# An image kernel with attention and a dynamic filter: attention shared with GpSimd, stores on SyncE, the filter's subtraction a group later

## The chip, the cores and the metric

The kernel runs on one core of one Trainium2 chip. A core has TensorE (matrix products into PSUM), VectorE, ScalarE, GpSimd (which works on SBUF), and SyncE, which issues transfers. Each engine runs its own instructions in order and waits for others through semaphores. The metric is the device time of one launch in microseconds; 32 images are worked through one after the other.

## The reference, cut to what matters

Two layers over x of shape (32, 64, 128, 128). The first:

```python
x_norm = _layernorm(x_nhwc, g1, b1)                      # over the 64 channels
Q = (x_flat @ Wq).reshape(B, H, W, nh, hd)...            # 8 heads of 8; K and V alike
scores = jnp.einsum('bnhwd,bmhwd->bnmhw', Q, K) / hd ** 0.5
attn = jax.nn.softmax(scores, axis=2)                    # over the heads m, pixel by pixel
a = jnp.einsum('bnmhw,bmhwd->bnhwd', attn, V)
y = relu(x_norm + a @ W_O)
y = relu(y @ ffn1_w.T + ffn1_b) @ ffn2_w.T + ffn2_b
out = relu(layernorm(y) + x)
```

So attention is between the eight heads of one pixel: 64 scores a pixel, each a sum of 8 products. The second layer normalises again, takes a Fourier transform over the image (magnitude and phase of 65 columns), and filters the spectrum with a filter that depends on it:

```python
filt = softmax(head(...), over the 9 taps)               # 3 x 3 taps for every place and channel
out = sum over the taps of (patches * filt)
```

Then come the inverse transform and a 3 x 3 convolution block with a squeeze-and-excite gate.

## The kernel before

Each image passes seven stages in order on all engines. Two are pipelines, in which a step works on several tiles at once.

**Attention** (functions `a_pe`, `a_act`, `a_dve`, `a_pool`). The image is cut into 16 tiles (NCH) of 512 columns (CH, four rows of 128 pixels, for two halves of the image). Step k works on tile k in `nx` (centring, variance, normalisation), k-1 in `qk` (keys and values L331, queries L337, product of queries and keys L537), k-2 in `sm` (sum over the head dimension L487, maximum L489, shift L491, exponential L443, sum and division L505 to L520, product with values L551), k-3 in `at` (values summed by 32 transposes L362, product with WO L397, residual L398, ReLU L469), k-4 in `ff` (L385, L458, L401, L472), k-5 in `rs` (L497, L500, L407) and k-6 in `nt` (second normalisation, L393, L466). Steps 0 to 7 are written out, 8 to 15 are a loop, 16 to 21 drain. The order within a step is each engine's list, written by hand; three variances share one bank of PSUM (L353, L377, L414), each followed by a logarithm and an exponential on ScalarE (L421, L423). The queries lie in PSUM, which GpSimd doesn't reach; PROD holds the 4096 products of queries and keys of a tile, and there is one of it.

**Filter** (`d_pe`, `d_dve`, `d_act`, `d_pool`). 65 groups (NF), one for each column of the spectrum. A group makes 9 taps of 128 logits in three banks of PSUM (L879, two sets of banks), takes the maximum over the taps (L908), subtracts it by three products with the negative identity (L897), makes the exponential of all 1152 on ScalarE (L944), multiplies it with the shifted windows on GpSimd (L956), sums it on VectorE (L915), sums the products over the taps by transposes on TensorE (L888, L891), and divides (L935, L937, L919). The logits, the maximum, the subtraction and the exponential of a group are all in the same step; on TensorE the transposes of the group three before it come between the logits and the subtraction. The exponentials lie in EE with the tap innermost, so that the sum reads neighbours:

```python
act.activation(EE[q % 2].rearrange("p (n b t) -> p b t n", b=3, t=3), logits(q), ACT.Exp)
e = EE[q % 2].rearrange("p (y i j) -> p i j y", i=3, j=3)
```

**The end of an image** (`f_act`, `f_sync`). TensorE projects into the output (L1127), VectorE adds it (L1246), ScalarE issues 16 stores (L1192), two for each pair of tiles, and SyncE loads the next image's x over each pair once its stores have landed (L1305). TensorE's first product of the next image (L346) waits for the first XFIRST = 2 pairs, the product at k = 4 for all others.

Of the kernel before, what the change touches and what calls it, by code (L numbers as in the profile page):

```python
# [20 lines left out]
P = 128  # L21
# [31 lines left out]
def build(nc, x, vec, tabs, wqkv, wo, f1t, f2, l1t, dwt, gct, head, head_b, w1t, d9, se1t, se2t, w2t, ones, out):  # L53
    n_img = x.shape[0]
    ctx = ExitStack()
    with ctx:
# [54 lines left out]
        PROD = part(RPC * 2 * 512)  # L111
        PV = [part(RPC * 2 * 512) for _ in range(2)]
# [80 lines left out]
        s_attn_projected = sem("s_attn_projected")  # L193
        s_ln1 = sem("s_ln1")
# [230 lines left out]
        def a_act(act, im, k, u, live):  # L425
            nx, qk, sm, at, ff, rs, nt = live
            if qk:
# [4 lines left out]
                for half in range(2):  # L432
                    act.wait_ge(s_kv_made, im * (NCH * 2) + 2 * c + half + 1)
                    act.activation(kv[:, 2 * half:2 * half + 2], bank(BANK_KV[half]).rearrange("p (r j c) -> p r j c", r=2, j=2),
                                   ACT.Copy).then_inc(s_kv_copied, 1)
            if nx:
# [30 lines left out]
            if at:  # L467
                act.wait_ge(s_attn_projected, im * NCH + k - 2)
# [10 lines left out]
        def a_dve(dve, im, k, u, live):  # L479
            nx, qk, sm, _, _, rs, nt = live  # L480
# [46 lines left out]
            if qk:  # L527
# [3 lines left out]
                if later(c):  # L531
                    dve.wait_ge(s_scores, im * NCH + c)
                q = bank(BANK_Q).rearrange("p (g n d) -> p g n d", g=2 * RPC, n=NH)
                kf = KV[(u - 1) % 4][:, 0:RPC * W].rearrange("p (g m d) -> p g m d", g=2 * RPC, m=NH)
                pr = PROD.rearrange("p (g n m d) -> p g n m d", g=2 * RPC, n=NH, m=NH)
                shape = [P, 2 * RPC, NH, NH, HD]
                dve.tensor_tensor(pr, q.unsqueeze(3).broadcast_to(shape),  # L537
                                  kf.unsqueeze(2).broadcast_to(shape), ALU.mult).then_inc(s_qk_products, 1)

        def a_pool(pool, im, k, u, live):  # L540
            if live[2]:
# [324 lines left out]
        def logits(q):  # L866
            return PS[:, 3 * (q % 2):3 * (q % 2) + 3, 0:3 * P].rearrange("p b (t n) -> p b t n", t=3)
# [3 lines left out]
        def d_pe(pe, im, b, u, full):  # L871
            if now := at(b, u, 1, full):
# [3 lines left out]
                if later(n, 2):  # L876
                    pe.wait_ge(s_filt_exp, im * NF + n - 1)
                for t in range(T9):
                    i = pe.matmul(bank(b0 + t // 3, P, (t % 3) * P), HWG[:, t * P:(t + 1) * P], LOCP[q],  # L879
                                  start=(t % 3 == 0), stop=(t % 3 == 2), skip_group_check=True)  # L880
                i.then_inc(s_filt_logits, 1)
            if old := at(b, u, 4, full):
# [10 lines left out]
            if now:  # L893
                pe.wait_ge(s_filt_max, im * NF + n + 1)
                mx = MXF[q % 2].unsqueeze(1).broadcast_to([P, 3, P])
                for j in range(3):
                    i = pe.matmul(bank(b0 + j, 3 * P), NEGI[:, :], mx, start=False, stop=True,  # L897
                                  skip_group_check=True)
                i.then_inc(s_filt_shifted, 1)

        def d_dve(dve, im, b, u, full):
            if now := at(b, u, 1, full):
                q, n = now
                dve.wait_ge(s_filt_logits, im * NF + n + 1)
                if later(n, 2):
                    dve.wait_ge(s_filt_shifted, im * NF + n - 1)
# [613 lines left out]
```

## Time and profile before

| | us |
|---|---|
| Median of 3 runs | 28533.01 |
| Lowest and highest run | 28512.22 to 28536.02 |
| The profiled execution, its own time | 28529.79 |
| Its span, first to last instruction | 28528.0 |
| TensorE busy (matmul) | 23256.8, 82% |
| VectorE busy | 19791.7, 69% |
| ScalarE busy | 17912.2, 63% |
| GpSimd busy | 14215.7, 50% |
| GpSimd's multiply in the filter (2080 of them) | 6798.3 |
| VectorE's product of queries and keys (512) | 2260.0 |

A profile row names the line of the kernel, the engine (PE is TensorE, PEld its weight loads, DVE VectorE, ACT ScalarE, POOL GpSimd, SP SyncE), the operation, what it writes and reads, and its time. The share of busy time is a mean over stages that are bound by different engines. Idle time in brackets tells which engine's instruction ended it. A matrix product of fp32 shows as two or more instructions.

### The profile page before, as it was taken

How to read it: one execution, taken by the hardware profiler on the slowest of the kernel's cores; microseconds unless marked ns; L12 is line 12 of the kernel's file. 1: busy time of each engine (PE TensorE's matmuls, PEld its weight loads, DVE VectorE, ACT ScalarE, POOL GpSimd, SP SyncE). 2: the span in 40 equal slices, each digit the busy share in tenths (PEclk: the TensorE clock that was granted, in tenths of full speed). 3: DMA queues.
4: the chain of work that ended last, by engine and by line, in shares of the span. 5: the costliest groups of instructions: out<-in, count | busy, mean ns of one | idle time of the engine just before them, and what ended most of it. 6: DMA issues, size and time to landing. Idle time of an engine off the chain costs nothing.

```text
span 28528.0 us, 401309 instructions
## 1 busy us (share of the span) xinstructions
PE 23256.8 (82%) x127364; PEld 17398.2 (61%) x127364; DVE 19791.7 (69%) x22029; ACT 17912.2 (63%) x27073; POOL 14215.7 (50%) x6609
## 2 busy tenths in 40 slices
PE   7888878878788887888878878788887887878888
PEld 5566665666656666566665666656666566665666
DVE  7666676666766667666676666766667666676666
ACT  6566665666656666566665666656666566665666
POOL 4455544455444554445544455444554445544455
PEclk9899998999989899898998999999899899999999
DMA  0101101011010110101101011010110101101011
GB/s 20 35 24 35 23 23 35 24 35 23 23 35 24 35 23 23 35 24 35 23 23 35 24 35 23 23 35 24 35 24 22 35 24 35 26 19 35 25 34 29
DMA packets 952914, 796.00 MB, mean 28 GB/s; under 512 B 70450, under 2 KB 861138, under 8 KB 951604
## 3 DMA queue, kind: packets, MB, share of 16 engines
q1 hardware_dynamic: 910708, 645.79, 10.6%
q10 hardware_dynamic: 40960, 134.25, 1.5%
q8 instruction: 702, 11.50, 0.2%
q14 instruction: 544, 4.46, 0.0%
HBM read 138.57 MB, written 134.22 MB: 10 GB/s over the span
## 4 chain that ended last, share of the span: by engine, by line
PE 47%; DVE 26%; ACT 11%; issue 5%; DMA 4%; SPq 3%; POOL 2%; ACTq 1%; DVEq 1%; POOLq 0%
DVE parts L908 10%; PE ps L879 8%; PE ps L897 6%; DMA arena<-arena 4%; DVE ps L487 3%; PE ps L1080 3%; DVE arena L537 3%; SPq L1290 2%; PE ps L331 2%; PE ps L362 2%; PE ps L591 2%; PE ps L993 2%; PE ps L995 2%; PE ps L1004 2%; PE ps L353 1%
## 5 line engine op out<-in xcount | busy, mean ns | idle before, releaser
L956 POOL TENSOR_TENSOR arena<-arena 128x1152 f32<-128x1152 f32 x2080 | 6798.3, 3274 | 729.0 <-ACT arena L944 657.8
L551 POOL TENSOR_TENSOR arena<-arena 128x1024 f32<-128x1024 f32 x2048 | 3972.8, 1974 | 5406.3 <-DVE arena L520 3697.4
L944 ACT ACTIVATE arena<-ps 128x1152 f32<-128x1152 f32 x2080 | 4800.8, 2308 | 1073.0 <-PE ps L897 1073.0
L1263 POOL TENSOR_TENSOR parts<-arena,vectors 64x520 fp32r<-64x520 f32 x2048 | 2919.6, 1426 | 4092.3 <-ACT parts L1141 4013.0
L908 DVE TENSOR_REDUCE parts<-ps 128x128 fp32r<-128x1152 f32 x2080 | 2824.1, 1358 | 1057.8 <-PE ps L879 1053.8
L915 DVE TENSOR_REDUCE arena<-arena 128x128 f32<-128x1152 f32 x2080 | 2813.7, 1353 | 303.3 <-ACT arena L944 269.2
L1080 PE MATMUL ps<-parts,w_conv 128*128 128x512 f32 x9216 | 2754.0, 444 | 10.4 <-DVE parts L1208 10.4
L879 PE MATMUL ps<-parts 128*128 128x128 f32 x18720 | 2503.5, 281 | 294.2 <-ACT parts L929 294.2
L879 PEld LDWEIGHTS ps<-parts 128*128 128x128 f32 x18720 | 2502.0, 201 | 370.1 <-ACT parts L929 296.9
L888 PE MATMUL ps<-tables,arena 128*128 128x128 f32 x18720 | 2473.8, 278 | 113.3 <-POOL arena L956 113.3
L897 PE MATMUL ps<-parts,neg_identity 128*128 128x384 f32 x6240 | 1716.8, 385 | 948.3 <-DVE parts L908 948.3
L1080 PEld LDWEIGHTS ps<-parts,w_conv 128*128 128x128 f32 x9216 | 1796.8, 195 | 804.6 <-issue 407.7
L487 DVE TENSOR_REDUCE ps<-arena 128x512 f32<-128x4096 f32 x512 | 2267.2, 4428 | 20.3
L537 DVE TENSOR_TENSOR arena<-ps,arena 128x4096 f32<-128x4096 f32 x512 | 2260.0, 4414 | 0.0
L362 PEld LDWEIGHTS ps<-tables,arena 128*128 128x128 f32 x16384 | 1846.6, 140 | 489.6 <-issue 481.9
L888 PEld LDWEIGHTS ps<-tables,arena 128*128 128x128 f32 x18720 | 2049.5, 143 | 129.5 <-POOL arena L956 128.4
L1199 DVE SCALAR_TENSOR_TENSOR arena<-arena,ps 128x512 f32<-128x512 f32 (+1 forms) x1024 | 704.7, 688 | 2034.7 <-ACT arena L1135 2034.7
L831 POOL TENSOR_TENSOR arena<-arena 128x416 f32<-128x416 f32 (+1 forms) x128 | 155.3, 1213 | 3923.6 <-ACT arena L773 3923.6
L362 PE MATMUL ps<-tables,arena 128*128 128x128 f32 x16384 | 1940.2, 273 | 0.0
L897 PEld LDWEIGHTS ps<-parts,neg_identity 128*128 128x128 f32 x6240 | 1030.9, 196 | 1429.9 <-DVE parts L908 1429.9
L1135 ACT ACTIVATE arena<-ps,vectors 128x512 f32<-128x512 f32 x1024 | 699.5, 683 | 1504.0 <-PE ps L1087 1500.8
L421 ACT ACTIVATE arena<-ps,vectors 128x512 f32<-128x512 f32 x1536 | 1056.3, 688 | 853.4 <-PE ps L377 330.3
(171 smaller groups left out, 47811.8 us busy)
## 6 DMA issues: line engine op xcount, KB each, us to landing
arena<-arena SPq DMA_DIRECT2D x2048, 128.0 KB, 2.5
x_chan<-x_dram SPq DMA_DIRECT2D x512, 256.0 KB, 5.6
out_dram<-x_chan ACTq DMA_DIRECT2D x512, 256.0 KB, 5.5
arena<-arena SPq DMA_DIRECT2D x384, 152.0 KB
arena<-arena SPq DMA_DIRECT2D x128, 384.0 KB, 8.6
arena<-arena SPq DMA_DIRECT2D x384, 108.0 KB, 2.7
arena<-arena SPq DMA_DIRECT2D x64, 512.0 KB, 5.2
arena<-arena SPq DMA_DIRECT2D x64, 480.0 KB, 7.3
```

Source lines behind the costliest of these rows:

```text
L362: i = pe.matmul(bank(BANK_SUM, W, r * W), pvv[:, r, m], IDN, start=(r == 0 and m == 0), stop=(r == RPC - 1 and m == NH - 1), is_transpose= ...
L487: dve.tensor_reduce(bank(BANK_SC), lay3(PROD, HD), X, ALU.add).then_inc(s_scores, 1)
L537: dve.tensor_tensor(pr, q.unsqueeze(3).broadcast_to(shape), kf.unsqueeze(2).broadcast_to(shape), ALU.mult).then_inc(s_qk_products, 1)
L551: pool.tensor_tensor(pv[:, r], pb[:, r].unsqueeze(4).broadcast_to(shape), v[:, r].unsqueeze(2).broadcast_to(shape), ALU.mult).then_inc(s_p ...
L879: i = pe.matmul(bank(b0 + t // 3, P, (t % 3) * P), HWG[:, t * P:(t + 1) * P], LOCP[q], start=(t % 3 == 0), stop=(t % 3 == 2), skip_group_c ...
L888: pe.matmul(bank(6 + qo % 2, P), PD[qo][:, t * P:(t + 1) * P], IDN, start=(t == 0), stop=False, is_transpose=True, skip_group_check=True)
L897: i = pe.matmul(bank(b0 + j, 3 * P), NEGI[:, :], mx, start=False, stop=True, skip_group_check=True)
L908: dve.tensor_reduce(MXF[q % 2], logits(q).rearrange("p b t n -> p n b t"), mybir.AxisListType.XY, ALU.max).then_inc(s_filt_max, 1)
L944: act.activation(EE[q % 2].rearrange("p (n b t) -> p b t n", b=3, t=3), logits(q), ACT.Exp).then_inc(s_filt_exp, 1)
L956: pool.tensor_tensor(d, e, win, ALU.mult).then_inc(s_filt_products, 1)
L1080: pe.matmul(bank(2 + mu % 4), CW1[:, t * P:(t + 1) * P], rows[:, t // 3:t // 3 + 4, t % 3:t % 3 + W], start=(t == 0), stop=False)
L1263: pool.tensor_tensor(lay3(XW2[mu % 2], XPW)[part_], x_rows, vec_of("unit")[part_].unsqueeze(2).broadcast_to([C, 4, XPW]), ALU.mult).then_i ...
```

## The change

Four edits, made together.

1. **Attention.** VectorE multiplies queries and keys for two of the four rows of a tile; GpSimd does the other two, in two instructions, ahead of its product with the values. ScalarE copies their queries from PSUM into a new tile QS first. The residual is no longer a product with the identity on TensorE: VectorE adds it in PSUM as the last operation of its step, and the ReLU waits for that. On ScalarE the exponential of the scores is moved ahead of the square of the next tile and of the third root.
2. **Stores.** SyncE issues the stores, with the reload of pair j-1 behind the store of pair j, and XFIRST is 1.
3. **Filter, order.** The subtraction and the exponential of a group come one step after its logits; on TensorE the subtraction stands before the transposes. GpSimd's multiply, the sum and the division follow with one step more of lag; the division is VectorE's first operation of a step. The loop drains one step longer.
4. **Filter, layout.** The nine taps lie in banks of 4, 4 and 1 (before 3, 3, 3), and each bank has its own exponential and its own release. EE has pairs of places innermost, taps outside them.

```diff
-        XFIRST = 2
+        XFIRST = 1
+        QK_POOL = 2
@@ a_pe
+                    pe.wait_ge(s_q_copied, im * NCH + c)
...
-                pe.matmul(bank(BANK_SUM), WO[:, :], OS, start=True, stop=False)
-                pe.matmul(bank(BANK_SUM), IDN, XN[(u - 3) % 4], start=False, stop=True).then_inc(s_attn_projected, 1)
+                pe.matmul(bank(BANK_SUM), WO[:, :], OS, start=True, stop=True).then_inc(s_attn_projected, 1)
@@ a_act
+            if qk:
+                act.wait_ge(s_q_made, im * NCH + c + 1)
+                if later(c):
+                    act.wait_ge(s_qk_pool, im * (NCH * QK_POOL) + QK_POOL * c)
+                act.activation(QS, bank(BANK_Q, QK_POOL * W, QK_DVE * W), ACT.Copy).then_inc(s_q_copied, 1)
+            if sm:
+                act.wait_ge(s_scores_shifted, im * NCH + k - 1)
+                act.activation(bank(BANK_SC), bank(BANK_SC), ACT.Exp, scale=HD ** -0.5).then_inc(s_score_exp, 1)
...
-            if sm:
-                act.wait_ge(s_scores_shifted, im * NCH + k - 1)
-                act.activation(bank(BANK_SC), bank(BANK_SC), ACT.Exp, scale=HD ** -0.5).then_inc(s_score_exp, 1)
...
-                act.wait_ge(s_attn_projected, im * NCH + k - 2)
+                act.wait_ge(s_attn_residual, im * NCH + k - 2)
@@ a_dve
                 dve.wait_ge(s_qk_products, im * NCH + c + 1)
+                dve.wait_ge(s_qk_pool, im * (NCH * QK_POOL) + QK_POOL * (c + 1))
...
+                shape = [P, 2 * QK_DVE, NH, NH, HD]
...
+            if at:
+                dve.wait_ge(s_attn_projected, im * NCH + c + 1)
+                dve.tensor_tensor(bank(BANK_SUM), bank(BANK_SUM), XN[(u - 3) % 4], ALU.add).then_inc(s_attn_residual, 1)
@@ a_pool
+            if live[1]:
+                pool.wait_ge(s_q_copied, im * NCH + c + 1)
+                pool.wait_ge(s_kv_copied, im * (NCH * 2) + 2 * (c + 1))
+                if later(c):
+                    pool.wait_ge(s_scores, im * NCH + c)
+                for r in range(QK_POOL):
+                    pool.tensor_tensor(pr[:, QK_DVE + r], qs[:, r].unsqueeze(3).broadcast_to(shape),
+                                       kf[:, QK_DVE + r].unsqueeze(2).broadcast_to(shape), ALU.mult).then_inc(s_qk_pool, 1)
@@ d_pe: logits of the step's group bank by bank, then
+            if prev := at(b, u, 2, full):
+                pe.wait_ge(s_filt_max, im * NF + n + 1)
+                for j, (_, n_taps) in enumerate(BANKED):
+                    pe.matmul(bank(3 * (q % 2) + j, n_taps * P), NEGI[:, :], mx, start=False, stop=True,
+                              skip_group_check=True).then_inc(s_filt_shifted, 1)
@@ d_dve: division (lag 5), maximum (lag 1), sum (lag 3)
+                dve.tensor_reduce(DEN[q].rearrange("p (y i) -> p y i", i=2),
+                                  EE[q % 2].rearrange("p (y t i) -> p y i t", t=T9, i=2), X, ALU.add)
@@ d_act
+                e = EE[q % 2].rearrange("p (y t i) -> p t y i", t=T9, i=2)
+                for j, (t0, n_taps) in enumerate(BANKED):
+                    act.wait_ge(s_filt_shifted, (im * NF + n) * NB + j + 1)
+                    act.activation(e[:, t0:t0 + n_taps], l[:, t0:t0 + n_taps], ACT.Exp).then_inc(s_filt_exp, 1)
@@ d_pool
+                e = EE[q % 2].rearrange("p (y i j b) -> p i j y b", i=3, j=3, b=2)
+                d = PD[q].rearrange("p (i j y b) -> p i j y b", i=3, j=3, b=2)
+                win = bass.AP(win.tensor, win.offset, [list(win.ap[0]), [1, 3], [MPW, 3], [2, H // 2], [1, 2]])
@@ f_act: the 16 stores go; f_sync
+            store(0)
+            for j in range(1, NCH // 2):
+                store(j)
+                if more:
+                    refill(j - 1)
             if more:
+                refill(NCH // 2 - 1)
```

## Rows read from the trace of the kernel before

**Rows 1.** Busy time by window; columns are length, PE, PEld, DVE, ACT, POOL, clock, DMA.
```profile
8955.00:9235.00 280.00, 241.43 (x1100) 150.24 (x1098) 234.32 (x175) 187.64 (x298) 124.19 (x64) 0.97 0.00 1
9353.00:9583.00 230.00, 195.37 (x1430) 177.32 (x1430) 188.83 (x195) 188.46 (x261) 212.38 (x65) 0.96 0.01 3
9109.50:9170.98 61.48, 59.29 (x281) 38.13 (x280) 58.37 (x44) 47.03 (x77) 30.87 (x17) 1.00 0.00 0
9400.00:9550.00 150.00, 131.06 (x999) 118.47 (x998) 131.27 (x137) 130.90 (x181) 147.91 (x46) 1.00 0.00 0
```

**Rows 2.** Timeline, one step of attention's loop; columns are start, duration, engine, line.
```profile
9132.46 1.02 PE L377 MATMUL ps<-arena,tables 128*128 128x512 f32 x2
...
9134.24 0.63 ACT L423 ACTIVATE arena<-arena 128x512 f32<-128x512 f32 x1
...
9135.80 4.41 DVE L537 TENSOR_TENSOR arena<-ps,arena 128x4096 f32<-128x4096 f32 x1
9135.87 0.71 ACT L455 ACTIVATE arena<-arena,vectors 128x512 f32<-128x512 f32 x1
...
9137.12 1.02 PE L397 MATMUL ps<-arena,w_o 128*128 128x512 f32 x2
...
9137.98 1.02 PE L398 MATMUL ps<-arena,tables 128*128 128x512 f32 x2
...
9139.90 0.69 ACT L472 ACTIVATE arena<-ps,vectors 128x512 f32<-128x512 f32 x1 [0.26 <-PE ps L401]
...
9140.64 1.12 PE L414 MATMUL ps<-arena,tables 128*128 128x512 f32 x2
...
9147.84 1.02 PE L377 MATMUL ps<-arena,tables 128*128 128x512 f32 x2
```

**Rows 3.** Timeline of VectorE in an early step of attention (k = 3).
```profile
9867.46 4.43 DVE L487 TENSOR_REDUCE ps<-arena 128x512 f32<-128x4096 f32 x1
...
9872.65 0.70 DVE L491 TENSOR_TENSOR ps<-ps,arena 128x512 f32<-128x512 f32 x1
...
9876.02 0.74 DVE L525 SCALAR_TENSOR_TENSOR arena<-ps,vectors,arena 128x512 f32<-128x512 f32 x1
...
9881.13 4.43 DVE L487 TENSOR_REDUCE ps<-arena 128x512 f32<-128x4096 f32 x1
```

**Rows 4.** Groups by line, shapes apart; the first and last show min/median/max.
```profile
L956 POOL TENSOR_TENSOR arena<-arena x62: 3200/3274/3305, 9375.1 to 9577.7; 128x1152 f32<-128x1152 f32 x62
...
L551 POOL TENSOR_TENSOR arena<-arena 128x1024 f32<-128x1024 f32 x2048 | 3972.8, 1974 | 5406.3 <-DVE arena L520 3697.4 <-PE ps L362 1708.9
L944 ACT ACTIVATE arena<-ps 128x1152 f32<-128x1152 f32 x2080 | 4800.8, 2308 | 1073.0 <-PE ps L897 1073.0
L434 ACT ACTIVATE arena<-ps 128x512 f32<-128x512 f32 x1024 | 563.4, 588 | 312.1 <-PE ps L331 311.2
L621 ACT ACTIVATE arena<-ps 128x198 f32<-128x198 f32 x704 | 211.8, 361 | 337.2 <-PE ps L591 337.2
L908 DVE TENSOR_REDUCE parts<-ps 128x128 fp32r<-128x1152 f32 x2080 | 2824.1, 1358 | 1057.8 <-PE ps L879 1053.8
L915 DVE TENSOR_REDUCE arena<-arena 128x128 f32<-128x1152 f32 x2080 | 2813.7, 1353 | 303.3 <-ACT arena L944 269.2
L1042 DVE SCALAR_TENSOR_TENSOR arena<-arena 128x520 f32<-128x520 f32 x256 | 286.1, 1118 | 27.3 <-ACT arena L1013 27.3
...
L831 POOL TENSOR_TENSOR arena<-arena x128: 1062/1229/1335, 416.3 to 28033.8; 128x416 f32<-128x416 f32 x96, 128x448 f32<-128x448 f32 x32
```

**Rows 5.** Timeline at the seam between two images, by engine.
```profile
9809.80 18.14 ACTq L1192 DMA_DIRECT2D out_dram<-x_chan  x16
9833.36 0.60 ACT L438 ACTIVATE arena<-ps 128x512 f32<-128x512 f32 x1 [28.74 <-issue]
...
9805.15 16.62 PE L1127 MATMUL ps<-arena 128*64 128x512 f32 x64 [0.83 <-DVE arena L1241]
9825.14 2.07 PE L346 MATMUL ps<-x_chan,tables 128*128 128x512 f32 x2 [3.36 <-DMA x_chan<-x_dram]
```

More of the change, by code:

```diff
@@ L111, in build @@
         PROD = part(RPC * 2 * 512)
+        QS = part(2 * W)
         PV = [part(RPC * 2 * 512) for _ in range(2)]
@@ L479, in a_dve @@
         def a_dve(dve, im, k, u, live):
-            nx, qk, sm, _, _, rs, nt = live
+            nx, qk, sm, at, _, rs, nt = live
             sc = lay3(bank(BANK_SC), NH)
@@ L866, in logits @@
         def logits(q):
-            return PS[:, 3 * (q % 2):3 * (q % 2) + 3, 0:3 * P].rearrange("p b (t n) -> p b t n", t=3)
+            return PS[:, 3 * (q % 2):3 * (q % 2) + 3, :].rearrange("p b n -> p (b n)")[:, 0:T9 * P]
+        BANKED = [(t0, min(4, T9 - t0)) for t0 in range(0, T9, 4)]
+        NB = len(BANKED)
         head_in = LOC.rearrange("p (q k y) -> p k q y", q=NQ, y=QY)
@@ L875, in d_pe @@
                 pe.wait_ge(s_head_in_part1, im * NF + n + 1)
[L876 to L880, printed above, removed]
-                i.then_inc(s_filt_logits, 1)
+                for j, (t0, n_taps) in enumerate(BANKED):
+                    if later(n, 2):
+                        pe.wait_ge(s_filt_exp, (im * NF + n - 2) * NB + j + 1)
+                    for t in range(n_taps):
+                        i = pe.matmul(bank(b0 + j, P, t * P), HWG[:, (t0 + t) * P:(t0 + t + 1) * P], LOCP[q],
+                                      start=(t == 0), stop=(t == n_taps - 1), skip_group_check=True)
+                i.then_inc(s_filt_logits, 1)
+            if prev := at(b, u, 2, full):
+                q, n = prev
+                pe.wait_ge(s_filt_max, im * NF + n + 1)
+                for j, (_, n_taps) in enumerate(BANKED):
+                    mx = MXF[q % 2].unsqueeze(1).broadcast_to([P, n_taps, P])
+                    pe.matmul(bank(3 * (q % 2) + j, n_taps * P), NEGI[:, :], mx, start=False, stop=True,
+                              skip_group_check=True).then_inc(s_filt_shifted, 1)
             if old := at(b, u, 4, full):
@@ L892, in d_pe @@
                           is_transpose=True, skip_group_check=True).then_inc(s_filt_weighted, 1)
[L893 to L899, printed above, removed]
-        def d_dve(dve, im, b, u, full):
+        def d_dve(dve, im, b, u, full):
+            if old := at(b, u, 5, full):
+                q, n = old
+                dve.wait_ge(s_filt_sum_inv, im * NF + n + 1)
+                dve.tensor_tensor(FMP[:, bass.ds(n * P, P)], bank(6 + q % 2, P), RDN[q % 2],
+                                  ALU.mult).then_inc(s_filtered, 1)
             if now := at(b, u, 1, full):
@@ L929, in d_act @@
                 act.activation(lay3(LOCP[q], QY), head_in[:, bass.ds(n, 1)].squeeze(1), ACT.Copy).then_inc(s_head_in_part1, 1)
-            if old := at(b, u, 4, full):
+            if old := at(b, u, 5, full):
                 q, n = old
@@ L964, in filter_loop @@
                     stage(eng, im, b, u, True)
-            for u in range(NF % DU + 4):
+            for u in range(NF % DU + 5):
                 stage(eng, im, NF // DU, u, False)
@@ L1186, in f_act @@
             act.activation(SM[:, 4:5], bank(6, 1, 8), ACT.Relu, bias=vec_of("se2b3")).then_inc(s_se2_relu, 1)
-            for j in range(NCH // 2):
-                act.wait_ge(s_out_ready, im * NCH + 2 * j + 2)
-                cols = slice(j * 2 * CH, (j + 1) * 2 * CH)
-                for h in range(2):
-                    act.dma_start(halves(out)[bass.ds(im, 1), h, :, cols].squeeze(0),
-                                  XC[h * C:(h + 1) * C, cols]).then_inc(s_written[j], 16)
         def f_dve(dve, im):
@@ L1291, in f_sync, with store, refill @@
                                          lay3(XNE[u % 2][h * C:(h + 1) * C], W)).then_inc(s_rows_moved[u], 16)
+            def store(j):
+                sp.wait_ge(s_out_ready, im * NCH + 2 * j + 2)
+                cols = slice(j * 2 * CH, (j + 1) * 2 * CH)
+                for h in range(2):
+                    sp.dma_start(halves(out)[bass.ds(im, 1), h, :, cols].squeeze(0),
+                                 XC[h * C:(h + 1) * C, cols]).then_inc(s_written[j], 16)
+            def refill(j):
+                sp.wait_ge(s_written[j], (im + 1) * 32)
+                x_load(sp, im + 1, j, 0 if j < XFIRST else 1)
+            store(0)
[3 more added lines that the diff above has]
+                    refill(j - 1)
             if more:
-                for j in range(NCH // 2):
-                    sp.wait_ge(s_written[j], (im + 1) * 32)
-                    x_load(sp, im + 1, j, 0 if j < XFIRST else 1)
+                refill(NCH // 2 - 1)
         def halves(a):
```

58 lines of the change are left out of this document (29 added, 29 removed).

## The prediction

> **What bounds the kernel now.** I read the stretches first, cut at one image of the middle (all 32 take about 891 us). The reader is to see two long pipelines that hold 510 of these 891 us: attention with 280 us and the filter with 230 us [rows 1]. The other stages are not edited. The change touches a third place, the seam between two images, where the output is stored and the next image is loaded.
>
> In the attention's loop TensorE is busy 59.29 and VectorE 58.37 of 61.48 us, four steps of 15.37: 14.8 and 14.6 us a step. ScalarE has 11.8, GpSimd 7.7 [rows 1]. So neither of the two full engines alone sets the 15.37. The timeline of one step shows what does: TensorE's variance product (9132.46) releases ScalarE's logarithm, whose exponential starts at 9134.24; three more ScalarE operations in order end with the one at 9135.87; that releases the transposes and the product with WO (9137.12), the residual's product (9137.98) and one more, which releases ScalarE's square (9139.90), and that TensorE at 9140.64, which comes round to the same variance product at 9147.84: 15.38 us [rows 2]. This ring of TensorE and ScalarE is the bound; VectorE is next. In the early steps, where the later parts of the pipeline are not live, VectorE is the bound: reduction to reduction is 13.67 us [rows 3].
>
> In the filter GpSimd is busy 147.9 of 150 us [rows 1]: 61 intervals of its multiply fill 202.6 us, 3.32 us each, of which 3.274 are the instruction [rows 4]. VectorE, ScalarE and TensorE have 131 of 150, 2.9 us a group [rows 1]. So the filter gets faster only if that multiply does, and then by 0.3 to 0.4 us at most before VectorE stops it.
>
> At the seam ScalarE issues 16 stores in 18.14 us and starts its first square of the next image at 9833.36, although TensorE's product for it began at 9825.14 and took 2.07 us [rows 5].
>
> **Attention, part by part.** VectorE's product of queries and keys loses two of four rows: 4.41 to about 2.25 us by its own row [rows 2], and takes on the residual's addition, 0.70 us by the row of the scores' shift, which also adds a tile of SBUF to 512 elements in PSUM [rows 3]. TensorE drops one product: 9137.98 minus 9137.12, 0.86 us. ScalarE adds a copy of 256 elements, about 0.38 by the 0.588 of 512 [rows 4]. GpSimd adds two multiplies of 1024: 1.97 each by its row [rows 4]; that row has one operand that stands still over the inner 8 elements, so up to 2.35 is possible. I take 2.1, which makes GpSimd 7.7 + 4.2 = 11.9 us a step, hidden: the new multiply can start when the reduction has read the products (4.4 us into the step) and ScalarE has copied the queries (about 5.5), ends near 9.7, and the value products start near 10.0 as now; they end 2.9 us into the next step, TensorE wants them at 6.7.
>
> The ring changes in one link. Product with WO to the square's product was 9140.64 - 9137.12 = 3.52 us. Without the residual's product it would be 0.86 less. But the ReLU now waits for VectorE, which waits for the product: 1.06 (its end) + 0.74 (addition) + 0.50 (ReLU, to the square's start) + 0.74 (square, to TensorE) = 3.04 us. VectorE must be there in time: the exponential ends 2.41 us after the variance product's start, its scaling takes 0.74 [rows 3] and the halved product 2.28, 5.4 in all; the product with WO ends after 5.7, so it waits for TensorE. The ring is 15.38 - 0.48 = 14.90 us: the step is 0.5 us shorter though VectorE and TensorE lose 1.5 and 0.86. Eight steps in the loop: 3.9 us an image; three draining steps with the same link: 1.4.
>
> Early steps, VectorE-bound: the first product is 2.2 us shorter, before anything else waits. In the following ones the halving gives 2.16 and the residual takes 0.68. But ScalarE now makes the scores' exponential (ready 6.5 us after the reduction's start: the shift at 5.19, its 0.70, and 0.6 for 512 elements) ahead of the square of the next tile, which moves the root behind it: 6.5 + 0.5 + 1.0 (TensorE) + 0.7 + 0.7 = 9.5 us where VectorE's scaling starts at 8.56 now [rows 3]. So 12.4 us for the step without the residual, 13.1 with it, 13.7 once the square's product precedes, against 13.6 to 14.4 now: 3.2 us over k = 2 to 7. Sum of attention: 2.2 + 3.2 + 3.9 + 1.4 = 10.7 us an image.
>
> **Filter.** What hangs on access patterns I bound by rows. GpSimd now reads the exponentials with 36 bytes between elements: 2.84 ns an element, against 1.93 where inner elements adjoin [rows 4]. The change puts pairs side by side. Ends: 3.27 us if pairs help nothing, 2.22 by the other row. The window it multiplies with also gets split in pairs, one tap in three of them misaligned, so I take 2.6. ScalarE writes the exponentials at 36 bytes: 2.31 us for 1152, 2.0 ns an element, against 1.15 for 512 adjoining; ScalarE's copy of 198, which writes runs of three, takes 0.361, hardly above the fixed part that the 512 imply [rows 4]. In three parts of 512, 512 and 128 it is 0.59 + 0.59 + 0.28 less overlaps, 1.4 us if pairs are like runs of three, 2.5 if like single elements; I take 1.5. With the 0.75 of its three small operations ScalarE needs 2.3 to 3.3 a group. VectorE's sum now reads at steps of 8 bytes: 1.353 if that costs nothing, and by the row where it writes 520 elements far apart (1.118 us, 2.1 ns an element) up to 2.3 [rows 4]; I take 1.36, as the maximum reads PSUM at steps of 512 bytes in 1.358 [rows 4]. VectorE's group is then 1.42 + 1.27 + 0.28 = 2.97 us. TensorE no longer stops for the maximum between its 9 transposes and the subtraction: its issue is 0.96 + 1.0 + 0.1 + 0.6 = 2.7. So VectorE bounds, at 3.00: 0.32 us less in each of 61 intervals, 19.5 us. At the head, where TensorE runs at its low clock and each group waits for product, maximum and subtraction in a row (4.6 us apart), the later subtraction brings the fourth multiply 2.4 us forward; the shorter last multiply gives 0.7. Sum: 22.6 us an image. Deferral itself adds no time at the tail, as the last group has the same operations in a row.
>
> The Trainium skill ("GPSIMD Engine Reference", Performance pitfalls for Q7 kernels) says that reads with over 8 bytes between elements cost about 2.9 cycles instead of 1.9. The trace agrees in direction, and by it the multiply would be 2.1 us, with no change to the sum, as VectorE bounds either way. A rule of "SBUF — State Buffer" (Specifications) asks two hits in each 16-byte line for full bandwidth: by it neither the pairs nor the 8-byte steps pay, which no row of before shows.
>
> **Seam.** The stores move to SyncE, two ahead of each reload. Each takes about 0.6 to 0.8 us to issue, so the 32 take some 22 us, about as the 16 reloads do now. ScalarE comes to its square free. TensorE's first product then waits for its own last projection (9805.15 + 16.62 = 9821.77) and for one chunk of x instead of two; that chunk's load is issued at about 9814 as now and lands some 5.5 us later, 9819.5. So product at 9821.8, square at 9823.9, where it is 9833.36 now: 9.4 us, 31 times. The other seven chunks are wanted at k = 2, about 9846, and should be there by 9840.
>
> **Sum.** The profiled execution took 28529.8 (its span is 28528.0), the median of the three runs is 28533. 32 x (10.7 + 22.6) + 31 x 9.4 = 1066 + 291 = 1357 us. Forecast: 28530 - 1357, about 27,170 us.
>
> **Rivals.**
> 1. The filter stays where it is: pairs don't help GpSimd (3.27 us), or don't help ScalarE (3.3 us a group). For it: its inner runs are two elements only. Against: the run-of-three row. The filter then gives 3 us, the time is 28530 - 32 x 13.7 - 291 = 27,800.
> 2. Attention gives nothing: GpSimd's multiplies are slowed by VectorE (its addition of 416 elements varies from 1.062 to 1.335 us [rows 4] while VectorE works on SBUF), so the reduction waits for them, or the residual's handover costs 0.5 us more than my 1.06 and 0.74. Then 27,510. The Trainium skill speaks against the move here ("GPSIMD Engine Reference", When to use GPSIMD and Key points: elementwise work belongs on VectorE, and the two contend for SBUF).
> 3. Slower than before: VectorE's sum at 8-byte steps costs what its far-apart writes do. One mechanism, one place: at 2.3 us the group is 1.42 + 2.22 + 0.28 = 3.92, 0.60 more than now, 36.6 an image in place of a gain of 19.5; with head and tail it is 28530 + 32 x (36.6 - 10.7 - 3.1) - 291 = 28,970. It decides from a group of 3.70 on (0.375 x 61 x 32 = 732 us, which attention, head and seam give), a sum of 2.07 us.
> 4. The reloads come late at k = 2, or the seam stays as it is: 291 less, 27,460.
>
> **How the numbers follow.** Forecast 0.52, rival 1 0.18, rival 2 0.11, rival 4 0.09, rival 3 0.10. The forecast's own range is 26,980 to 27,380 (GpSimd and ScalarE under VectorE, attention's ring 14.6 to 15.1). The range for 8 in 10 takes in rivals 1, 2 and 4: 26,950 to 27,900. A measurement of this kernel tells 0.2% (57 us) from no change; only rival 3 and mixtures near it end there or beyond: faster 0.88, same 0.02, slower 0.10.
>
> **What would show it.** In the profile after: the multiply of 1152 at 2.2 to 2.9 us and GpSimd no longer full in the filter; the exponential's parts at 0.55 to 0.6 and 0.3 us; the sum at 1.35; VectorE busy all but a few per cent of the filter, groups 3.0 us apart; the attention's loop at 14.9 with the residual's addition waiting for TensorE; ScalarE's first square 2.1 us after TensorE's first product. Wrong would be: any of the three access patterns at its dear end, or a reduction that idles for GpSimd.

## The result, and the profile after

The kernel takes 26,643.9 us after the change (26,631.1 to 26,662.6) against 28,526.8 before; the ratio is 0.9341, interval [0.9325, 0.9357]. That is faster, as forecast, but by 1883 us where 1357 were forecast, and 26,644 lies below the range. The profiled execution's span is 26,634.2 us.

Three windows of after, in the columns of [rows 1]: one image's attention, the filter, and the filter's steady part.

```profile
9188.00:9474.00 286.00, 242.42 (x1088) 152.72 (x1088) 211.25 (x192) 193.04 (x320) 198.36 (x96) 0.93 0.06 18
8758.00:8952.00 194.00, 183.72 (x1432) 175.76 (x1432) 182.27 (x201) 136.47 (x398) 176.14 (x65) 0.95 0.02 4
8790.00:8930.00 140.00, 140.00 (x1135) 135.21 (x1133) 140.00 (x155) 102.89 (x311) 139.29 (x52) 1.00 0.00 0
```

The filter fell from 235.2 us an image (first logits product 9353.65 to the first product of the next stage 9588.86) to 193.2 (8758.4 to 8951.6): 42.0 us, where 22.6 were forecast. In its steady part VectorE and TensorE show no idle time and GpSimd 0.7 us of 140, where VectorE had 131.27 of 150 [rows 1]. The groups of the page, to be laid beside [rows 4]:

```profile
L993 POOL TENSOR_TENSOR arena<-arena 128x1152 f32<-128x1152 f32 x2080 | 5635.1, 2743 | 554.4 <-ACT arena L981 527.2
...
L569 POOL TENSOR_TENSOR arena<-arena 128x1024 f32<-128x1024 f32 x1024 | 2397.0, 2363 | 2382.7 <-ACT arena L447 2122.4
L981 ACT ACTIVATE arena<-ps 128x512 f32<-128x512 f32 (+1 forms) x6240 | 2773.6, 527 | 1644.7 <-DVE arena L953 1273.2
L947 DVE TENSOR_REDUCE parts<-ps 128x128 fp32r<-128x1152 f32 x2080 | 2842.5, 1367 | 376.4 <-PE ps L913 373.1
...
L953 DVE TENSOR_REDUCE arena<-arena 128x128 f32<-128x1152 f32 x2080 | 2835.6, 1363 | 1.0
```

The multiply is 2.743 us (3.274 before), the three parts of the exponential 1.33 together (2.308), the sum at steps of 8 bytes 1.363 (1.353). None of the three came out at its dear end: the exponential and the sum are cheap, the multiply lies about halfway between its bounds. The timeline of two groups in the middle of the filter after (start, duration) shows how they follow each other:

```profile
8848.63 0.75 PE L921 MATMUL ps<-parts,neg_identity 128*128 128x512 f32 x3
...
8849.33 0.28 DVE L939 TENSOR_TENSOR arena<-ps,arena 128x128 f32 x1
8849.51 1.33 ACT L981 ACTIVATE arena<-ps 128x512 f32<-128x512 f32 x3 [0.70 <-DVE arena L953]
8849.53 1.35 DVE L947 TENSOR_REDUCE parts<-ps 128x128 fp32r<-128x1152 f32 x1
...
8850.23 1.28 PE L913 MATMUL ps<-parts 128*128 128x128 f32 x9
...
8850.79 1.35 DVE L953 TENSOR_REDUCE arena<-arena 128x128 f32<-128x1152 f32 x1
...
8852.05 0.28 DVE L939 TENSOR_TENSOR arena<-ps,arena 128x128 f32 x1
...
8852.25 1.35 DVE L947 TENSOR_REDUCE parts<-ps 128x128 fp32r<-128x1152 f32 x1
```

VectorE goes L947, L953, L939 at 0, 1.26, 2.52 and again at 2.72 us: instructions of 1.35, 1.35 and 0.28 us, 2.98 in sum, follow each other every 2.72 us, because each starts 0.08 or 0.09 us before the record of the one ahead ends. The logits' product (8850.23) starts while the exponential (8849.51, three parts) still runs: it has its first bank already.

Attention's loop and the seam, from timelines of after, to be laid beside [rows 2] and [rows 5]:

```profile
9307.34 4.42 DVE L500 TENSOR_REDUCE ps<-arena 128x512 f32<-128x4096 f32 x1
9322.22 4.42 DVE L500 TENSOR_REDUCE ps<-arena 128x512 f32<-128x4096 f32 x1
...
9335.43 1.02 PE L404 MATMUL ps<-arena,w_o 128*128 128x512 f32 x2
...
9336.49 0.70 DVE L555 TENSOR_TENSOR ps<-ps,arena 128x512 f32<-128x512 f32 x1 [0.33 <-PE ps L404]
```
```profile
9188.13 2.07 PE L353 MATMUL ps<-x_chan,tables 128*128 128x512 f32 x2 [2.37 <-issue]
...
9190.24 0.60 ACT L453 ACTIVATE arena<-ps 128x512 f32<-128x512 f32 x1 [20.66 <-PE ps L353]
```

The loop's step is 14.88 us (15.38 before; 14.90 forecast), and the residual waits 0.33 us for TensorE, as forecast. Projection's start to ScalarE's first square fell from 28.2 us (9805.15 to 9833.36) to 20.1: 8.1 us. First square to first reduction gave 2.1 us, first to last reduction 5.5 (221.3 to 215.8), and the drain (last reduction to the first product of the next stage, L591 before) 0.25 in the image compared, 49.96 to 49.71. That makes 7.8 us for attention and, with the filter's 42.0 and the seam's 8.1, 57.9 of the 59.2 us by which an image got shorter (1893.8 us of span over 32). But that image of before is not typical. Before, the drain varies between 50.0 and 52.9 us from image to image, 51.6 on the mean of the last 31 images; after, it is 49.5 to 50.1, 49.9 on the mean. Over all these images attention gave 2.0 us up to the first reduction, 5.7 between the reductions and 1.7 in the drain: 9.4 us.

### The profile page after: what moved, and what is told of

It reads as the page before. It is cut to its first block, busy times and chain, and to the rows that moved or that the text cites. A ratio compares the mean times of both kernels' runs of the same rounds, so it can differ in the third digit from the quotient of the medians.

```text
span 26634.2 us, 417659 instructions
## 1 busy us (share of the span) xinstructions
PE 22485.3 (84%) x126340; PEld 17192.7 (65%) x126340; DVE 18672.2 (70%) x22541; ACT 16109.8 (60%) x31745; POOL 15424.3 (58%) x7633
## 4 chain that ended last, share of the span: by engine, by line
PE 39%; DVE 23%; ACT 15%; issue 10%; DMA 5%; SPq 4%; DVEq 2%; POOL 2%; ACTq 0%; POOLq 0%
DVE arena L953 5%; DVE parts L947 5%; DMA arena<-arena 4%; PE ps L369 3%; PE ps L337 3%; SPq L1320 3%; PE ps L1117 3%; PE ps L384 2%; DVE ps L500 2%; PE ps L420 2%; PE ps L621 2%; PE ps L1030 2%; PE ps L1032 2%; PE ps L1164 2%; ACT arena L427 2%
## 5 line engine op out<-in xcount | busy, mean ns | idle before, releaser
L993 POOL TENSOR_TENSOR arena<-arena 128x1152 f32<-128x1152 f32 x2080 | 5635.1, 2743 | 554.4 <-ACT arena L981 527.2
L581 POOL TENSOR_TENSOR arena<-arena 128x1024 f32<-128x1024 f32 x2048 | 3972.2, 1975 | 144.0 <-DVE arena L533 144.0
L569 POOL TENSOR_TENSOR arena<-arena 128x1024 f32<-128x1024 f32 x1024 | 2397.0, 2363 | 2382.7 <-ACT arena L447 2122.4
L981 ACT ACTIVATE arena<-ps 128x512 f32<-128x512 f32 (+1 forms) x6240 | 2773.6, 527 | 1644.7 <-DVE arena L953 1273.2
L947 DVE TENSOR_REDUCE parts<-ps 128x128 fp32r<-128x1152 f32 x2080 | 2842.5, 1367 | 376.4 <-PE ps L913 373.1
L913 PE MATMUL ps<-parts 128*128 128x128 f32 x18720 | 2765.3, 293 | 311.6 <-ACT parts L963 298.4
L953 DVE TENSOR_REDUCE arena<-arena 128x128 f32<-128x1152 f32 x2080 | 2835.6, 1363 | 1.0
L500 DVE TENSOR_REDUCE ps<-arena 128x512 f32<-128x4096 f32 x512 | 2262.8, 4419 | 6.7 <-issue 0.3
L921 PE MATMUL ps<-parts,neg_identity 128*128 128x512 f32 (+1 forms) x6240 | 1600.2, 365 | 14.3 <-DVE parts L947 14.3
L1238 DVE TENSOR_TENSOR parts<-arena,parts 64x780 fp32r<-64x780 f32 x1024 | 1019.6, 996 | 787.3 <-ACT parts L1178 775.3
```

The source lines that it names most:

```text
L500: dve.tensor_reduce(bank(BANK_SC), lay3(PROD, HD), X, ALU.add).then_inc(s_scores, 1)
L569: pool.tensor_tensor(pr[:, QK_DVE + r], qs[:, r].unsqueeze(3).broadcast_to(shape), kf[:, QK_DVE + r].unsqueeze(2).broadcast_to(shape), ALU ...
L581: pool.tensor_tensor(pv[:, r], pb[:, r].unsqueeze(4).broadcast_to(shape), v[:, r].unsqueeze(2).broadcast_to(shape), ALU.mult).then_inc(s_p ...
L913: i = pe.matmul(bank(b0 + j, P, t * P), HWG[:, (t0 + t) * P:(t0 + t + 1) * P], LOCP[q], start=(t == 0), stop=(t == n_taps - 1), skip_group ...
L947: dve.tensor_reduce(MXF[q % 2], logits(q).rearrange("p (t n) -> p n t", t=T9), X, ALU.max).then_inc(s_filt_max, 1)
L953: dve.tensor_reduce(DEN[q].rearrange("p (y i) -> p y i", i=2), EE[q % 2].rearrange("p (y t i) -> p y i t", t=T9, i=2), X, ALU.add).then_in ...
```

## Experiments

Ratios are to the kernel before, run beside each; "after" is 0.9341.

**The three places one by one (e1, e2, e3).** Each applies only the hunks of its place to before; e1 keeps XFIRST = 2, e2 takes 1.

> Only the edits in attention, on the kernel before; the loads wait for two pairs as before. Theory (the three places add up, each worth what its stretch lost in the trace: 7.8 us an image here): loop steps 14.88 us apart, 28,530 - 32 x 7.8, about 28,280. Rival (the places help each other, for instance through TensorE's clock or the seam): above 28,380. My prediction had 10.7 us an image here, 28,190.

> Only the stores on SyncE and one pair of x instead of two for the first product, on the kernel before. Theory: ScalarE's first square comes 8.1 us earlier after the first projection (28.2 to 20.1 us), 31 times: about 28,280. Rival (the gain needs the other edits): under 150 us, above 28,380.

> Only the filter's edits, order and layout, on the kernel before. Theory: groups 2.74 us apart instead of 3.32, the filter 42 us shorter an image: 28,530 - 1,344, about 27,190. Rival (part of the 42 us comes from outside the filter, such as the clock or where tiles lie): above 27,350, groups above 2.8.

e1: 28,208.7 us, ratio 0.9890 [0.9873, 0.9906], 315 us less. e2: 28,279.9, 0.9915 [0.9899, 0.9932], 244 less. e3: 27,202.9, 0.9539 [0.9523, 0.9555], 1320 less. The sum, 1879 us, is the whole change's 1883, so the places don't act on each other by more than the runs can tell (each ratio's interval is about 47 us to either side). e1's 315 us are 9.8 an image: the 7.8 that its expectation took from one image fell short, and the mean of 9.4 fits. Against the forecast's terms: attention 342 forecast, 315 found; seam 291 and 244; filter 723 and 1320. The miss is the filter's.

**The filter's access patterns alone (e4).** Before's order and its single exponential; only the layout of the exponentials changes.

```
-  EE.rearrange("p (n b t) -> p b t n")
+  EE.rearrange("p (y b t i) -> p b t y i"), i = 2
-  window [[1, 3], [MPW, 3], [1, H]]
+  window [[1, 3], [MPW, 3], [2, H // 2], [1, 2]]
```

> Only the filter's layout on the kernel before: exponentials as pairs, GpSimd, ScalarE and VectorE read and write them so; one exponential over 3, 3 and 3 taps, subtraction and exponential in the step of the logits as before. Theory 1 (behind GpSimd stood a ring of TensorE and VectorE of nearly the same length: product, maximum 1.24 us after its start, subtraction 1.42 after that, next product 0.62 after that; 3.2 to 3.28 us): GpSimd's multiply 2.74 us, groups still 3.2 apart, about 28,250 to 28,450. Rival (GpSimd alone was the bound, as the prediction said): groups fall to VectorE's or GpSimd's 2.75 to 3.0 us, 27,300 to 27,800.

Measured 28,524.0 us, 1.0001 [0.9991, 1.001]: nothing, although the multiply fell to 2.732 us and the exponential to 1.253. The timeline of TensorE and VectorE in e4's filter shows what kept the pace:

```profile
9450.15 1.12 PE L879 MATMUL ps<-parts 128*128 128x128 f32 x9
...
9451.39 1.36 DVE L908 TENSOR_REDUCE parts<-ps 128x128 fp32r<-128x1152 f32 x1 [0.47 <-PE ps L879]
...
9452.81 0.79 PE L897 MATMUL ps<-parts,neg_identity 128*128 128x384 f32 x3 [0.42 <-DVE parts L908]
9453.49 1.22 PE L879 MATMUL ps<-parts 128*128 128x128 f32 x9
```

Logits' product, 1.24 us, maximum, 1.42, subtraction of the maximum, 0.68, next logits: 3.34 us in this turn, and 3.31 on the mean of the last 60 intervals of the multiply (9382.31 to 9581.18). The same ring is in before (1.24, 1.42 and 0.62 us at 9452.32, 9453.56, 9454.98, 9455.60). There it is as long as GpSimd's 3.27 us and stands hidden behind it. The subtraction a group later cuts it. The mean interval of the multiply over all images is 3.32 us in both kernels, so this ring alone holds the whole pace of before.

**The order alone (e5), and after with one exponential (e6).** e5 has the new order with before's layout, three banks of three taps and one exponential. e6 is after, its exponential in one instruction of 1152, so that product, sum and next logits wait for all of it:

```
-  for j, (t0, n_taps) in enumerate(BANKED):
-      act.wait_ge(s_filt_shifted, (im * NF + n) * NB + j + 1)
-      act.activation(e[:, t0:t0 + n_taps], ...)
+  act.wait_ge(s_filt_shifted, (im * NF + n + 1) * NB)
+  act.activation(e, l, ACT.Exp)
```

> Only the filter's order (subtraction and exponential a step later, before the transposes, multiply, sum and division with it) on the kernel before; banks of 3, 3 and 3 taps, one exponential, exponentials single as before. Theory 1 (two bounds of nearly one length, GpSimd's 3.27 us and the ring through the maximum; either edit alone leaves the other): GpSimd's multiply stays 3.27, groups 3.3 apart, only head and tail gain: 28,350 to 28,520. Rival (the order was the whole gain, GpSimd was never the bound): groups under 3.1, 27,900 or less.

> The changed kernel with one exponential of 1152 instead of three by bank. Theory (three parts cost ScalarE nothing that matters, and early release of banks isn't needed, since ScalarE is idle a quarter of the filter): exponential about 1.3 us, the logits wait for it to its end; groups 2.75 to 2.85 us, 26,640 to 26,900. Rival (release by bank carries part of the 42 us): groups 2.9 or more, 26,950 or above.

e5: 31,016.9 us, 1.0870 [1.0852, 1.0888]: 2486 us slower than before, outside what any theory said. e6: 27,840.4, 0.9760 [0.9743, 0.9776], 1196 us more than after; the theory that the split is a small matter fell. One timeline of each, e5 first:

```profile
9405.38 2.26 ACT L948 ACTIVATE arena<-ps 128x1152 f32<-128x1152 f32 x1 [1.41 <-PE ps L891]
...
9407.69 1.22 PE L883 MATMUL ps<-parts 128*128 128x128 f32 x9 [1.39 <-ACT arena L948]
...
9408.75 0.74 PE L891 MATMUL ps<-parts,neg_identity 128*128 128x384 f32 x3
...
9409.66 2.26 ACT L948 ACTIVATE arena<-ps 128x1152 f32<-128x1152 f32 x1 [1.41 <-PE ps L891]
```
```profile
9182.39 1.25 ACT L980 ACTIVATE arena<-ps 128x1152 f32<-128x1152 f32 x1 [1.41 <-PE ps L921]
...
9183.70 1.22 PE L913 MATMUL ps<-parts 128*128 128x128 f32 x9 [0.45 <-ACT arena L980]
...
9184.75 0.75 PE L921 MATMUL ps<-parts,neg_identity 128*128 128x512 f32 x3
...
9185.67 1.25 ACT L980 ACTIVATE arena<-ps 128x1152 f32<-128x1152 f32 x1 [1.34 <-PE ps L921]
```

The later subtraction breaks one ring and makes another. The logits' product takes the banks that the exponential reads, and the subtraction stands behind that product in TensorE's order: exponential, logits, subtraction, next exponential. In e5 it is 2.31 + 1.06 + 0.91 = 4.28 us, in e6 1.31 + 1.05 + 0.92 = 3.28. The difference, 1.00 us, is that of the exponentials, 2.26 against 1.25.

In e5 the ring is not all. TensorE waits in it, and its granted clock changes between its two levels all through the filter (0.86 on the mean of a stretch of 100 us, 1.00 in before and after). The nine transposes of a group take 1.14 us at 2.4 GHz and 2.12 at 1.2 GHz:

```profile
10200.00:10300.00 100.00, 75.03 (x481) 68.07 (x480) 63.82 (x66) 62.13 (x88) 70.77 (x23) 0.86 0.00 0
```
```profile
9400.72 2.12 PE L899 MATMUL ps<-tables,arena 128*128 128x128 f32 x9
...
9405.04 1.14 PE L899 MATMUL ps<-tables,arena 128*128 128x128 f32 x9
```

One group in seven takes over 5 us, most of it at the lower level. In the image shown the 61 intervals fill 276.6 us, 4.53 each, where 4.28 would make 261. So of e5's 2486 us the ring's own length makes about 1870 ((4.28 - 3.32) x 61 x 32) and the lower clock about 500; the filter's head makes most of the rest.

Release bank by bank lets the product start behind the first part, and only then do the groups come at 2.72. So the three edits of the filter are one: layout alone gives nothing, order alone costs 2486 us, both without the parts give about a tenth of what e3 gave (e6 is 1196 us above after, e3 1320 below before). Order and parts without the layout were not run; GpSimd's multiply of 3.27 us would stand there, so I expect little from it, but that is argued. Nor was the subtraction tried ahead of the logits' product in TensorE's order, which would also cut the second ring.

**What stands at 2.72 (e7, e8, e9), and whether a pair's place matters (e10).** From after: GpSimd's product over six of nine taps (e7), VectorE's sum over six (e8), both (e9), and the window of one column for all three (e10). All four leave a part of the filter out or read wrong pixels, so they tell times only.

```
e7, e9:  window [[1, 2], [MPW, 3], [2, H // 2], [1, 2]], d[:, 0:2], e[:, 0:2]
e8, e9:  EE.rearrange("p (y t i) -> p y i t")[:, :, :, 0:6]
e10:     window [[0, 3], [MPW, 3], [2, H // 2], [1, 2]]
```

> The kernel after with GpSimd's product over six of the nine window taps (two of the three columns i); the products of the third column are left at what an earlier phase wrote, so part of the filter is not computed. The multiply should fall from 2.74 us to about 6/9 of it, 1.8 us. Theory 1 (GpSimd at 2.735 us and VectorE at 2.72 us a group are level, TensorE stands behind them at 2.63): the groups stay at 2.72 us, so at most 0.015 us x 62 x 32 = 30 us less, 26,600 to 26,640 us. Rival (GpSimd alone sets the pace, VectorE's three instructions fit because they only wait for it): groups at 2.63 us or less, about 200 us less, 26,440 us or below.

> The kernel after with VectorE's sum of the exponentials over six of the nine taps (banks 0 and 1), so the divisors are wrong by the third bank; the sum falls from 1.35 us to about 0.9 us. Theory 1: GpSimd's 2.735 us still holds the groups, no change that the times can tell, 26,640 us. Rival (VectorE alone sets the pace, GpSimd's 2.74 us would overlap): groups near 2.63 us, about 200 us less, 26,440 us.

> Both cuts together: GpSimd's product over six taps and VectorE's sum over six taps. Theory 1: TensorE is next, groups at 2.62 to 2.63 us as at the filter's start (8776.20, 8778.82, 8781.45), so 0.1 us x 62 x 32 = 200 us less, about 26,440 us. Rival (a ring through the exponential's parts, logits and subtraction stands at 2.7 us whatever GpSimd and VectorE do): groups stay at 2.7 us or more, 26,600 us or above.

> The kernel after with GpSimd reading the window of column 0 for all three columns i (wrong pixels for two of the three), so that every pair of window values begins on an even element. What it tells is the duration of the multiply: if pairs that begin on an odd element cost, it falls below 2.74 us (by a tenth or more); the rival is that only the number of pairs counts, and it stays at 2.74 us. The time stays within 30 us of 26,640 us in both, since VectorE's 2.72 us stands right behind.

e7: 26,632.9 us, 0.9336 [0.9321, 0.9352]. e8: 26,612.5, 0.9330 [0.9314, 0.9346]. e9: 26,430.6, 0.9264 [0.9249, 0.9280], 213 us less than after. Either engine relieved alone gives 11 and 31 us, which the runs don't tell from nothing; both give 213. The windows say which engine is full, e7 first, then e8, in the columns of [rows 1]:

```profile
8790.00:8930.00 140.00, 140.00 (x1134) 135.48 (x1133) 140.00 (x156) 102.34 (x307) 97.64 (x52) 1.00 0.00 0
8790.00:8930.00 140.00, 136.65 (x1116) 128.59 (x1115) 127.68 (x156) 102.18 (x306) 140.00 (x53) 1.00 0.00 0
```

With GpSimd light VectorE stays full and the groups come every 2.72 us on the mean of all images. With VectorE light GpSimd is full, and they come every 2.69. So VectorE holds the pace, GpSimd stands 0.03 us behind it, and TensorE is next: its subtractions in e9's timeline come every 2.63 to 2.64 us. That TensorE shows 140.00 of 140 in after and in e7 does not make it the bound, since e9 runs the same products faster.

```profile
8847.16 0.75 PE L921 MATMUL ps<-parts,neg_identity 128*128 128x512 f32 x3
...
8849.79 0.75 PE L921 MATMUL ps<-parts,neg_identity 128*128 128x512 f32 x3
...
8852.43 0.75 PE L921 MATMUL ps<-parts,neg_identity 128*128 128x512 f32 x3
```

e10 took 26,651.2 us in one run; its multiply is 2.749 us where after's is 2.743. Where a pair begins costs nothing that these durations show.

**Attention and the seam (e11 to e14).** All from after. e11 moves the scores' exponential on ScalarE behind the square of the next tile; e12 puts it behind the third root too, as before; e13 gives the residual back to TensorE; e14 sets XFIRST = 2.

```
 e11, a_act
-if sm: exponential of the scores
 if nx: square of the next tile
+if sm: exponential of the scores
 if nt: third root
 e13, a_pe
-pe.matmul(bank(BANK_SUM), WO, OS, start=True, stop=True)
+pe.matmul(bank(BANK_SUM), WO, OS, start=True, stop=False)
+pe.matmul(bank(BANK_SUM), IDN, XN[(u - 3) % 4], start=False, stop=True)
```

> The kernel after with ScalarE's exponential of the scores moved behind the square of the next tile (still ahead of the third root). Theory (in the early steps the square waits for the exponential, and the first root is late for VectorE's scaling by it): the scaling no longer waits 2.01 us at k = 2 and 0.96 us at k = 3, some of it at the next steps too, so 3 to 4 us an image less, 26,520 to 26,550 us. Rival (the square is late for another reason, the copies of keys and values): no change, 26,640 us.

> The kernel after with the exponential of the scores where it stood before: behind the square and behind the third root, ahead of the first. Up to k = 5 no third root is live, so there it is the order of e11. Theory (the loop's ring of TensorE, VectorE and ScalarE goes past the scores' exponential): loop steps stay at 14.88 us, the time is that of e11, 26,520 to 26,550 us. Rival (in the loop the exponential behind the root makes VectorE late for the halved product and so for the residual): loop steps of 15.0 us or more, 8 of them an image, and the time within 40 us of 26,640 us or above.

> The kernel after with the attention's residual added by TensorE's identity product again, ReLU behind it. Theory (the ring read from before: this link was 3.52 us and became 3.04): loop steps go from 14.88 to 15.36 us, eight or nine of them and three draining steps, 5 us an image, less what VectorE gets back in the early steps (its addition of 0.70 us leaves k = 3 to 7, up to 3 us): 26,700 to 26,800 us. Rival (GpSimd's share of the keys' product made the loop shorter, not the residual): loop steps stay at 14.9 us or fall, and the time is 26,640 us or less.

> The kernel after with the wait of the next image's first product for two pairs of tiles instead of one, as before the change. The second pair's reload is issued 3.0 us behind the first's (9180.88 against 9177.86). Theory A (the 2.37 us at the seam are the landing of the first reload): the first product comes 3 us later, 31 times, 26,730 us. Theory B (something else holds TensorE until 9188.1, and the second pair has landed by then or just behind): at most 1 us a seam, 26,640 to 26,670 us.

e11: 26,544.9 us (26,525.3 to 26,551.2), 0.9306 [0.9293, 0.9318]: 99 us under after, with no overlap of the runs, and the best kernel here. e12: 26,545.3, 0.9307 [0.9294, 0.9319]; its loop steps are 14.88 us. VectorE's scaling by the first root at k = 2, after first, then e11:

```profile
9219.25 0.75 DVE L538 SCALAR_TENSOR_TENSOR arena<-ps,vectors,arena 128x512 f32<-128x512 f32 x1 [2.01 <-ACT arena L429]
```
```profile
9166.35 4.43 DVE L500 TENSOR_REDUCE ps<-arena 128x512 f32<-128x4096 f32 x1
...
9174.81 0.74 DVE L538 SCALAR_TENSOR_TENSOR arena<-ps,vectors,arena 128x512 f32<-128x512 f32 x1
...
9177.78 4.43 DVE L500 TENSOR_REDUCE ps<-arena 128x512 f32<-128x4096 f32 x1
```

The wait of 2.01 us is gone; the step is 11.43 us (13.53 after), and first to last reduction 212.4 (215.8): 3.4 us an image, 110 us by one image's trace, 99 by the runs.

e13: 26,823.3 us, 0.9404 [0.9391, 0.9417], 179 us more than after, 23 above the range given. Reductions in its loop:

```profile
9357.06 4.43 DVE L501 TENSOR_REDUCE ps<-arena 128x512 f32<-128x4096 f32 x1
9372.44 4.43 DVE L501 TENSOR_REDUCE ps<-arena 128x512 f32<-128x4096 f32 x1
9387.81 4.43 DVE L501 TENSOR_REDUCE ps<-arena 128x512 f32<-128x4096 f32 x1
```

15.37 us a step: the ring of before is back to a hundredth, with GpSimd still doing its share of the products. The last eight steps cost 3.1 us, the drain 2.2 in the image compared and 2.9 on the mean of the last 31, and the early steps give 1.6 back. With the mean that is 4.4 of the 5.6 us an image that the runs show, and I have not located the rest. GpSimd's share of the products was not run alone. If the pieces add, it is worth about 235 us: e1's 315, plus the 99 that the exponential's place costs (e12), less the 179 of the residual.

e14: 26,655.7 us, 0.9344 [0.9332, 0.9357], 12 us more than after. The first product of the next image starts at 9187.88 there, 3.05 us idle, though it waits for the second pair:

```profile
9181.01 1.59 SPq L1348 DMA_DIRECT2D x_chan<-x_dram  x2
...
9187.88 1.12 PE L353 MATMUL ps<-x_chan,tables 128*128 128x512 f32 x2 [3.05 <-issue]
```

The second pair is loaded 3.0 us behind the first; a wait for the landing would have cost 93 us over 31 images. So the landing of the first reload is not what TensorE waits for. What it is I have not shown. It also means that XFIRST = 1 is worth 12 us at most, and the seam's 244 come from moving the stores off ScalarE.

## Why the forecast missed

**The step that failed** is "VectorE's group is then 1.42 + 1.27 + 0.28 = 2.97 us ... So VectorE bounds, at 3.00". VectorE does bound, level with GpSimd (e7 to e9), but at 2.72. The 1.42 was a distance from start to start in before, in which the sum waited for the exponential; the pace of the pair without a wait is 1.26 [timeline of after]. The 0.28 was a duration, of which the next instruction overlaps 0.08, and 2.97 was taken as 3.00. The 61 intervals of 2.72 (168.80 us for the last 62 multiplies) gave 36.5 us an image where 19.5 were forecast: 17.0 us, 544 us over 32 images, about the whole miss of 526.

**The smaller terms** nearly cancel. The filter's head gave 5.0 us an image (first logits to fourth multiply, 21.5 to 16.5) where 2.4 were forecast. Attention gave 9.4 for 10.7 on the mean of the images. The first product gave 2.0 (2.2 forecast), the steps from k = 2 to 7 1.1 (3.2), the later ones 4.6 (3.9) and the drain 1.7 (1.4), so the miss is in the early steps (k = 2 13.53 us in the image shown, not 12.4). e11 shows the cause: the scores' exponential ahead of the square. I had put that delay in as "9.5 us where VectorE's scaling starts"; at k = 3 it is 9.6, but at k = 2 it started 10.55 us behind the reduction (9208.70), because TensorE's product there took 2.07 us, not the 1.0 of my sum: it ran at the lower of its two clocks (1.13 us at k = 3). The seam gave 8.1 for 9.4. My "product at 9821.8", right behind the last projection, took the 3.36 us wait [rows 5] for the load's; 2.37 of it is still there.

**A reading that was wrong without showing in the sum:** "the filter gets faster only if that multiply does". The multiply was half of the bound. Behind it, at the same 3.28 us, lay the ring of logits, maximum and subtraction, and e4 shows a faster multiply worth nothing alone. I also priced the split exponential by its length alone (1.5 us, 1.33 measured) and the later subtraction as free, and saw neither the ring that it breaks nor the one of 3.28 us that it makes unless the banks are released one by one. The forecast of a gain in the filter held because the change has all three parts. Neither ring was in the prediction, so that the gain came at all was luck as far as they are concerned.

**What held.** The attention's ring (14.90 forecast, 14.88; undone in e13, 15.37), GpSimd hidden there at 2.363 us a multiply (2.33 to 2.40 in all 1024, where 2.1 was taken and 2.35 was the upper end), the access patterns, with the multiply at 2.743 between its bounds (2.6 taken) and therefore not under VectorE but level with it, the stores on SyncE. TensorE's 2.7 a group was 2.64. Rival 1 (the filter stays) is what e4 is; its condition, dear pairs, did not occur, but its result comes from the ring. Rival 2 fell with e1, rival 4 with e2. Rival 3 fell with the sum's 1.363 us.

The multiply with pairs is 2.38 ns an element, with 36-byte steps 2.84. The Trainium skill ("GPSIMD Engine Reference", Performance pitfalls for Q7 kernels) says that reads with steps over 8 bytes cost about 2.9 cycles an element instead of about 1.9; from that ratio I estimate 2.1 us for the multiply. The trace agrees in direction but not in size, and the measured 2.743 decides. The prediction's lower bound, 1.93 ns, came from a row in which one operand stands still over the inner eight elements. In the filter both operands move, and the row of after that does so over adjoining elements, L569, has 2.363 us for 1024, 2.31 ns. Against that row pairs cost next to nothing: at 2.31 ns the multiply would take an estimated 2.66 us, so the 2.6 of the prediction was below what even adjoining elements give. The Trainium skill's "SBUF — State Buffer" (Specifications) wants two hits in each 16-byte line; VectorE's sum at 8-byte steps has them, and its 1.344 us in e4 against 1.353 agrees.

## What to carry to other kernels

When an engine is full, look for the loop of waits of the same length behind it before pricing its relief: follow one tile's buffer from writer to reader to next writer, in the old order and in the new one. Take an engine's pace from starts between which it did not wait, not from a sum of durations or from starts with a wait between them. Compare a stage over all images, not over one: one image made 0.25 us of a drain that gives 1.7 on the mean. A move that lets work run a group ahead also moves the moment at which its buffer is free, so price it together with how finely that buffer is released.

## What the runs showed of the hardware

- VectorE starts an instruction about 0.09 us before the record of the one ahead ends: 2.98 us of durations in 2.72 us. Where VectorE is the bound, this is 9% of the durations. It is so where the second does not read what the first wrote. Where it does, as the reduction L500 behind the product L550 in after, the second starts 0.04 us behind the end (9206.38 + 2.28 to 9208.70).
- In e5's filter TensorE's granted clock changed between 1.2 and 2.4 GHz, 0.86 on the mean of 100 us, and a group's nine transposes took 2.12 or 1.14 us. This turned a ring of 4.28 us into a mean of 4.53.
- ScalarE's exponential of 1152 elements takes 2.258 to 2.308 us when it writes single elements at 36-byte steps and 1.253 when it writes pairs, 1.09 ns an element, no more than the 1.15 of 512 adjoining ones [rows 4].
- GpSimd gains 0.53 us of 3.27 by pairs, wherever they begin (2.743 and 2.749 us), and takes 2.363 us for 1024 elements when both operands move, against 1.975 with one that stands still over the inner eight. So pairs (2.38 ns an element) are close to adjoining elements when both operands move (2.31).
